# Attention with 8 heads: row maxima turned by one transpose and spread by a mask, sums turned by plain transposes

### What is the reference?

```python
B, T, D = (4, 512, 256)          # run here as 2 batches of 1024 tokens
H, DH, E, SEL = (8, 64, 5, 2)
q = (x @ Wq).reshape(b, t, h, dh).transpose(0, 2, 1, 3)
k = (x @ Wk).reshape(b, t, h, dh).transpose(0, 2, 1, 3)
...
v = jnp.einsum('bthe,btek->bhtk', wv, xv)
scores = jnp.einsum('bhid,bhjd->bhij', q * scale, k)
probs = jax.nn.softmax(scores, axis=-1)
attn = jnp.einsum('bhij,bhjd->bihd', probs, v)
...
out = jnp.einsum('bthe,bthk,ekd->btd', mask_o, attn, Wo)
```

### Which lines change?

The two maxima of a query tile go to fixed columns of a 128-column tile, so that one transpose turns all eight columns. A mask on VectorE then spreads the result over the four query tiles and changes its sign, in place of two copies on ScalarE; the ones that the last score matmul multiplies by now cover four partitions per head. The sums are turned by four transposes in place of matmuls with a selecting matrix, so that VectorE finds the two parts of a sum apart and adds them ahead of the reciprocal.

```diff
-            select = k2.sb("select", [P, 2])
+            less_mask = k2.sb("less_mask", [P, TH])
             peak2 = k2.sb("peak2", [P, 2, TH, 2, 2])
-            peak = k2.sb("peak", [P, 2, TH, 2])
+            peak = k2.sb("peak", [P, 2, P])
...
                 def maxima(u):                       # TensorE
                     j = fill("maxima", u)
                     pe.wait_ge(combined, u + 1)
-                    for h in range(2):
-                        for t in range(TH):
-                            last = nc.tensor.transpose(st_ps[0:1, j, h, t * P:(t + 1) * P], peak[:, u % 2, t, h:h + 1], S.ident[:])
-                    last.then_inc(slot_done, 1)
+                    nc.tensor.transpose(st_ps[:, j, 0, 0:P], peak[:, u % 2, :], S.ident[:]).then_inc(slot_done, 1)
...
                     for t in range(TH):              # TensorE, turn(u)
-                        last = nc.tensor.matmul(st_ps[:, j, 1, t * 2:t * 2 + 2], sumsT[:, t * P:(t + 1) * P], select[:, :],
-                                                start=True, stop=True)
+                        last = nc.tensor.transpose(st_ps[:, j, 1, t * P:(t + 1) * P], sumsT[:, t * P:(t + 1) * P], S.ident[:])
                     last.then_inc(slot_done, 1)
...
-                def maxima(u):                       # ScalarE
-                    j = filled(act, "maxima", u)
-                    if u == 0:
-                        act.wait_ge(less_set, 1)
-                    if u >= 2:
-                        act.wait_ge(slot_done, slot["scores", (u - 1) * C - 1] + 1)
-                    for h in range(2):
-                        last = nc.scalar.activation(less[h * DH:h * DH + 1, u % 2, :], st_ps[0:1, j, h, :], ACT.Copy, scale=-1.0)
-                    last.then_inc(slot_empty[j], 1)
...
-                    nc.vector.memset(one[h * DH:h * DH + 1, :].bitcast(F32), 1.0).then_inc(one_set, 1)
...
+                    nc.vector.memset(one[h * DH:h * DH + TH, :].bitcast(F32), 1.0).then_inc(one_set, 1)
+                nc.vector.scalar_tensor_tensor(out=less_mask[:, :], in0=S.ident[:, 0:TH], scalar=-1.0, in1=S.ident[:, DH:DH + TH],
+                                               op0=ALU.mult, op1=ALU.subtract).then_inc(one_set, 1)
...
-                        nc.vector.tensor_tensor(peak[:, u % 2, :, :], peak2[:, u % 2, :, 0, :], peak2[:, u % 2, :, 1, :], ALU.max)\
-                            .then_inc(combined, 1)
+                        nc.vector.tensor_tensor(peak[:, u % 2, :].rearrange("p (h d) -> p d h", h=2)[:, 0:TH, :], peak2[:, u % 2, :, 0, :],
+                                                peak2[:, u % 2, :, 1, :], ALU.max).then_inc(combined, 1)
+
+                def maxima(u):                       # VectorE
+                    j = filled(dve, "maxima", u)
+                    if u == 0:
+                        dve.wait_ge(one_set, 4)
+                    if u >= 2:
+                        dve.wait_ge(slot_done, slot["scores", (u - 1) * C - 1] + 1)
+                    nc.vector.tensor_tensor(less[:, u % 2, :].rearrange("p (t q) -> p t q", t=TH),
+                                            st_ps[:, j, 0, 0:P].unsqueeze(1).to_broadcast([P, TH, P]),
+                                            less_mask[:, :].unsqueeze(2).to_broadcast([P, TH, P]), ALU.mult).then_inc(slot_empty[j], 1)
...
                 def divide(u):                       # VectorE
                     j = filled(dve, "turn", u)
-                    nc.vector.reciprocal(recip[:, :, :], st_ps[:, j, 1, 0:2 * TH].rearrange("p (t h) -> p t h", h=2)).then_inc(inverted, 1)
+                    parts = st_ps[:, j, 1, :].rearrange("p (t h i n) -> p t h i n", t=TH, h=2, i=2)
+                    nc.vector.tensor_copy(recip[:, :, :], parts[:, :, :, 0, 0]).then_inc(summed_up, 1)
+                    dve.wait_ge(summed_up, 2 * u + 1)
+                    nc.vector.tensor_tensor(recip[:, :, :], recip[:, :, :], parts[:, :, :, 1, 0], ALU.add).then_inc(summed_up, 1)
+                    dve.wait_ge(summed_up, 2 * u + 2)
+                    nc.vector.reciprocal(recip[:, :, :], recip[:, :, :]).then_inc(inverted, 1)
                     dve.wait_ge(inverted, u + 1)
...
                     if rows_at(2 * g + 1) is not None:
                         rows(rows_at(2 * g + 1))
+                    if k == 2 and u + 1 < U:
+                        maxima(u + 1)
                     if k == 1 and u > 0:
                         divide(u - 1)
```

More of the change, by code:

```diff
@@ L1064, in l0_ffn @@
             rpeak = flat[:, 6 * GE:6 * GE + NT * H]
-            (w_in, wv_in, qk_in, logit_done, logit_evac, logit_turned, gate_set, sig_done, gx_done, gx_evac, routed, cleared, less_set,
-             one_set, slot_done, aux_done, aux_empty, hi_set, lo_set, pv, out_evac, added, summed, sums_evac, combined, inverted,
+            (w_in, wv_in, qk_in, logit_done, logit_evac, logit_turned, gate_set, sig_done, gx_done, gx_evac, routed, cleared, peak_clear,
+             one_set, slot_done, aux_done, aux_empty, hi_set, lo_set, pv, out_evac, added, summed, sums_evac, combined, summed_up, inverted,
              v_own, v_done, y_own, y_done) = (
                 k2.sem(n) for n in ("w_in", "wv_in", "qk_in", "logit_done", "logit_evac", "logit_turned", "gate_set", "sig_done", "gx_done",
-                                    "gx_evac", "routed", "cleared", "less_set", "one_set", "slot_done", "aux_done", "aux_empty",
-                                    "hi_set", "lo_set", "pv", "out_evac", "added", "summed", "sums_evac", "combined", "inverted",
+                                    "gx_evac", "routed", "cleared", "peak_clear", "one_set", "slot_done", "aux_done", "aux_empty",
+                                    "hi_set", "lo_set", "pv", "out_evac", "added", "summed", "sums_evac", "combined", "summed_up", "inverted",
                                     "v_own", "v_done", "y_own", "y_done"))
@@ L1333, in _ @@
                     experts(TB + r, st_ps[:, r % 4 // 2, r % 2, :])
-                maxima(0)
                 for p in range(2):
@@ L1349, in _ @@
                             sums(which[0])
-                        elif kind == "maxima":
-                            maxima(*which)
                 outputs(U - 1)
@@ L1360, in _ @@
                 for h in range(2):
-                    nc.vector.memset(one[h * DH:h * DH + 1, :].bitcast(F32), 1.0).then_inc(one_set, 1)
[L1362 to L1365, removed]
+                    nc.vector.memset(one[h * DH:h * DH + TH, :].bitcast(F32), 1.0).then_inc(one_set, 1)
+                nc.vector.scalar_tensor_tensor(out=less_mask[:, :], in0=S.ident[:, 0:TH], scalar=-1.0, in1=S.ident[:, DH:DH + TH],
+                                               op0=ALU.mult, op1=ALU.subtract).then_inc(one_set, 1)
+                dve.wait_ge(peak_clear, 1)
                 dve.wait_ge(gate_set, NT // TOKENS)
@@ L1429, in _ @@
                     rows(r)
+                    if r == ROWS + 1:
+                        maxima(0)
                 choose(1, range(1))
@@ L1498, in _ @@
                 nc.gpsimd.memset(wo[:, CHUNKS - 1, :], 0.0).then_inc(wo_clear, 1)
-                nc.gpsimd.memset(less[:, :, :].bitcast(F32), 0.0).then_inc(less_set, 1)
-                pool.wait_ge(less_set, 1)
+                nc.gpsimd.memset(peak[:, :, :], 0.0).then_inc(peak_clear, 1)
+                pool.wait_ge(peak_clear, 1)
                 for i in (K, Q):
```

### What did one profiled run look like?

How to read it: one execution, slowest core, us unless ns; L and a number is a source line. 1 busy time by engine, 2 the same in 40 slices (tenths; PEclk the granted TensorE clock), 3 DMA queues, 4 the chain that set the end, 5 groups by cost and what they waited for, 6 DMA issues and landing times. The chain is left out here.

```text
span 2232.6 us, 28489 instructions
## 1 busy us (share of the span) xinstructions
PE 1797.5 (81%) x9391; PEld 1137.9 (51%) x9395; DVE 1121.7 (50%) x1767; ACT 804.6 (36%) x1267; POOL 679.1 (30%) x474
## 2 busy tenths in 40 slices
PE   3757899999996896886599947983998996959990
PEld 1424344444445675345367736762443443948880
DVE  5785777677764776472422244556332443540002
ACT  4255344444444454663333333560111222612220
POOL 2311757799861200000011022001222443402215
PEclk9578899999998898897599977995998998559995
DMA  3001000000000000307211114014454885855433
GB/s 117 0 1 33 1 1 1 1 1 1 1 1 21 1 1 1 64 1 287 100 31 33 26 51 166 2 38 163 167 177 174 293 290 210 339 198 152 153 113 115
DMA packets 96935, 196.70 MB, mean 88 GB/s; under 512 B 19014, under 2 KB 59168, under 8 KB 96576
## 3 DMA queue, kind: packets, MB, share of 16 engines
q1 hardware_dynamic: 68704, 121.49, 14.7%
q0 software_dynamic: 21984, 73.55, 10.7%
q10 hardware_dynamic: 6144, 0.31, 0.2%
HBM read 131.61 MB, written 63.70 MB: 87 GB/s over the span
## 5 line engine op out<-in xcount | busy, mean ns | idle before, releaser
L1376 DVE TENSOR_REDUCE peak_l0nb<-aux_ps_l0nb 128x2 f32<-128x1024 f32 x123 | 149.8, 1218 | 104.2 <-PE aux_ps_l0nb L1128 104.1
L1297 ACT ACTIVATE probs_l0nb<-st_ps_l0nb 128x1024 f32<-128x1024 f32 x128 | 124.8, 1024 | 100.6 <-PE st_ps_l0nb L1159 100.5
L2842 PE MATMUL y_ps_l_up<-w_up_l3w,xT_l_up 128*128 x312 | 144.3, 606 | 6.7 <-issue 4.1
L2842 PE MATMUL y_ps_l_gate<-w_gate_l3g,xT_l_gate 128*128 x312 | 142.0, 599 | 0.4 <-issue 0.4
L2842 PE MATMUL y_ps_l_down<-w_down_l3n,xT_l_down 128*128 x624 | 142.0, 381 | 0.0
L1172 PE MATMUL out_ps_l0nb<-probs_l0nb,v_l0nb 128*64 128x512 f32 x512 | 135.2, 618 | 0.0
L2533 POOL DMA_INDIRECT xb_l_gate<-xn_scratch,tokengate_l3w x39 | 37.2, 954 | 286.1 <-issue 195.2
L2842 PEld LDWEIGHTS y_ps_l_down<-w_down_l3n,xT_l_down 128*128 128x128 f32 x624 | 116.4, 192 | 14.5
L1395 DVE TENSOR_TENSOR total_l0nb<-probs_l0nb 128x1024 f32<-128x1024 f32 x64 | 109.4, 1712 | 4.4 <-ACT probs_l0nb L1297 4.4
L2886 DVE COPY yb_l_gate<-y_ps_l_gate 128x1024 f32<-128x1024 f32 x39 | 47.7, 1224 | 104.6 <-PE y_ps_l_gate L2842 104.6
L2886 DVE COPY yb_l_up<-y_ps_l_up 128x1024 f32<-128x1024 f32 x39 | 47.8, 1225 | 101.8 <-PE y_ps_l_up L2842 101.8
(11 more groups left out here) (587 smaller groups left out, 4022.5 us busy)
## 6 DMA issues: line engine op xcount, KB each, us to landing
l_y_gate<-yb_l_gate SPq DMA_DIRECT2D x39, 512.0 KB, 3.2
l_y_up<-yb_l_up SPq DMA_DIRECT2D x39, 512.0 KB, 4.9
w_l2w<-L_ffn_w_dram SPq DMA_DIRECT2D x16, 1024.0 KB, 11.9
w_gate_l3g<-L_w_gateT_dram SPq DMA_DIRECT2D x8, 1024.0 KB, 14.3
w_up_l3w<-L_w_upT_dram SPq DMA_DIRECT2D x8, 1024.0 KB, 12.5
l_inter<-w_gate_l3g SPq DMA_DIRECT2D x16, 512.0 KB, 6.0
w_down_l3n<-L_w_downT_dram SPq DMA_DIRECT2D x8, 1024.0 KB, 10.6
l_y_down<-yb_l_down SPq DMA_DIRECT2D x39, 128.0 KB, 1.7
```

The costliest lines, as they stand in the source:

```text
L1297: nc.scalar.activation(probs[:, p % RING, :, :], st_ps[:, j, :, :], ACT.Exp, scale=DH ** -0.5)\
L1376: nc.vector.tensor_reduce(peak2[:, u % 2, r // 2, r % 2, :], row_banks(number)[0][:, :, :], AX.X, ALU.max).then_inc(aux_empty, 1)
L2842: last = nc.tensor.matmul(y_ps[:, r % 2, n * WIDE:(n + 1) * WIDE], xT[:, r % 2, c * P:(c + 1) * P], w[:, ds(e, 1), c, n * WIDE:(n + 1) * W ...
```

### What were the times without the change?

| What | Value |
|---|---|
| Time, median of 3 runs | 2239.5 us (2237.07 to 2240.58) |
| The profiled execution's own time | 2234.42 us |
| Its span in the profile | 2232.6 us |
| Granted TensorE clock, mean | 0.872 of full speed |
| TensorE busy | 1797.5 us, 81% of the span |
| VectorE busy | 1121.7 us, 50% |
| ScalarE busy | 804.6 us, 36% |
| GpSimd busy | 679.1 us, 30% |

### Did it help?

About level: a run takes 0.4% less time than it did.

| What | Before | After |
|---|---|---|
| Time, median | 2238.42 us (5 runs) | 2229.77 us (5 runs, 2224.72 to 2234.28) |
| Ratio, 95% interval | | 0.996 (0.9943 to 0.9978) |
| The profiled execution's own time | 2234.42 us | 2234.28 us |
| Its span | 2232.6 us | 2232.6 us |
| TensorE busy | 1797.5 us | 1784.4 us |

What follows compares the result with a forecast made beforehand. The prediction took TensorE to set the steady attention loop's pace. It summed 8 x 1.25 + 8 x 0.2 = 11.6 us and little at the loop's start: 2239.5 - 11.5 = 2228 us, range 2217 to 2239 us.

Steps and rivals of the forecast that it cites:

- TensorE's saving, 0.75 us for the maxima and 0.5 us for the sums per half unit: TensorE's turns in the attention loop: one maxima turn replaces eight, four plain sums turns replace eight passes; 1.25 us per half unit.
- VectorE's added work, about 1.1 us per half unit: VectorE in each half unit: spread 0.69 us, copy and add 0.21 us each; about 1.3 us with waits.
- TensorE sets the pace, so 1.25 us arrives in each of the eight first halves of a unit: First halves: TensorE busy 27.34 of 28.00 us, VectorE's added work falls into idle time; 8 x 1.25 us saved.
- 0.2 us arrives in each second half: Second halves: sums' 0.5 us unseen, division's added 0.45 to 0.6 us comes through, leaving about 0.2 of 0.75 us.
- Little at the loop's start: Start of the attention loop: little saving expected beyond the 11.6 us summed over 16 half units.
- The strongest way to slower, the spread landing where TensorE waits: All 16 half units: 1.3 us enters against 0.75 us saved, 9 us slower, 2248 us; slower by over 0.2%: chance 0.09.

### Why was the forecast right in its result and wrong in its steps?

The forecast was 2228 us by 11.5 us saved; 2229.8 us was measured, 8.7 us saved, inside its range. A unit below is the attention of a pair of heads, in two half units of 512 queries; half units are timed from one combination of the maxima (VectorE's 128x8 maximum, one per half unit) to the next.

Main cause of the measured gain, as far as it is shown: the shorter turn of the sums lets the combination of the maxima start ahead of a GpSimd operation instead of behind one in the two early units of the loop, which makes each of them 1.7 us shorter (55.20 to 53.48 us). The four later units gain nothing and become 0.25 us longer each (53.67 to 53.92 us): what TensorE saves on the maxima is waited off behind GpSimd, and what it saves on the sums goes into VectorE's longer division. So the two early units gave 3.4 us, the four later ones took 1.0 us back, and the first half unit (0.8 us), the last one (0.4 us) and the stretch behind it (1.0 us) gave 2.2 us, which makes 4.6 us of the 8.7 by the traces. Where the rest lies stays open: the parts behind the loop, which no edit touches, took between 1546.9 and 1553.8 us in the eight traces. With one part of the change alone the kernel took 2233.7 us (sums) and 2233.8 us (maxima), 3.1 and 2.1 us under the kernel before, so that the times alone do not tell the parts apart; the traces do.

- *TensorE's saving, 0.75 us for the maxima and 0.5 us for the sums per half unit.* Near in size: the maxima's turn fell from 0.96 to 0.26 us. The sums' turn fell from 0.81 to 0.44 us, so 0.37 us in place of 0.5; the forecast had taken the 0.95 us that its matmuls last for the time in which they hold the queue. A unit holds 2.4 us less of TensorE's work. With most of GpSimd's additions and multiplications cut to 2 of 64 columns in both kernels, 2.1 us of that arrived per unit and the changed loop was 14.4 us shorter.
- *VectorE's added work, about 1.1 us per half unit.* Right in size: 683 ns for the spread, 160 and 163 ns for the copy and the addition. That it takes saved time back holds for the copy and the addition only: they leave GpSimd's multiplication of the outputs no sooner behind TensorE's turn (2.60 us against 2.56 before). The spread takes nothing back: with it moved to ScalarE the steady half units stayed the same to 0.05 us and the kernel took 2229.46 us.
- *TensorE sets the pace, so 1.25 us arrives in each of the eight first halves of a unit.* This is the step that failed. TensorE was busy for 98% of the time in a unit, but its few waits tied it to VectorE's row reductions, and these stood behind additions that wait for GpSimd. A first half gained 0.45 us, and that only from the sums: with the maxima part alone its time stayed that of before to 0.03 us (30.05 us).
- *0.2 us arrives in each second half.* Wrong in both directions: 1.26 us in the early units (25.16 to 23.90 us) and a loss of 0.72 us in the later ones (23.62 to 24.34 us). The early gain comes with one wait, seen in VectorE's and GpSimd's timelines. Before the change the combination starts 0.22 us behind the start of GpSimd's addition and lasts until that is over:

```profile
325.36 2.72 DVE L1381 TENSOR_TENSOR peak_l0nb<-peak_l0nb 128x8 f32<-128x8 f32 x1
```

```profile
325.14 2.92 POOL L1495 TENSOR_TENSOR y_l0n<-y_l0n,ytmp_l0nb 128x1280 f32<-128x1280 f32 x1
```

After the change it starts 0.28 us ahead of it, and GpSimd does the waiting (3.84 us in place of 2.92):

```profile
325.69 0.23 DVE L1363 TENSOR_TENSOR peak_l0nb<-peak_l0nb 128x8 f32<-128x8 f32 x1
```

```profile
325.97 3.84 POOL L1496 TENSOR_TENSOR y_l0n<-y_l0n,ytmp_l0nb 128x1280 f32<-128x1280 f32 x1
```

  In the later units of the kernel before that combination already took 0.23 us, so there was nothing to gain; VectorE's additions of the probabilities, earlier by what TensorE had saved, waited longer for GpSimd's operations, and the 64 of them took 123.8 us instead of 109.4.
- *Little at the loop's start.* Too low: in the traces the first half unit gave 0.8 us. The loop's last stretch, from the last combination to the next part's first transpose, gave 1.0 us (38.55 to 37.51 us), which the forecast did not name. Both came with the maxima part alone as well. In both places GpSimd stands idle until a division is done, in the kernel before for 22.9 us up to 293.16 us and for 8.4 us up to 662.66 us.
- *The strongest way to slower, the spread landing where TensorE waits.* It did not happen; with the spread off VectorE the additions waited the longer (1956 ns each in place of 1935), so that its time was one that they would have waited anyway.

That the total came near is luck: gains that were not foreseen (the early units, the loop's ends), and some 4 us that no trace places, stood in for the gain per half unit that did not come.

### What carries over to other kernels?

A busy share of 98% does not make an engine the one that sets the pace: before counting its saved time as won, look at what the work just behind the saving waits for, and whether that is an instruction whose duration varies (here one shape of addition between 1.21 and 3.08 us). Such a spread in one group's durations was here the sign of a second engine in the way; the end of that engine's operation, not the start of the waiting one, was then the time to count from. A change of about half a microsecond was worth 1.7 us here, or nothing, depending on whether it let an instruction start ahead of such an operation or still behind it.

### What did the runs show of the hardware?

- A VectorE addition of two SBUF tiles that starts while a GpSimd tensor operation runs ended 1.07 to 1.17 us behind that operation's end, against 1.21 us in all when it runs free (an addition that started within 0.02 us of GpSimd's operation came out either way). A combination of 128x8 elements took from 0.17 us to 2.74 us in the same way, and ended within 0.05 us of GpSimd's operation. Row reductions from PSUM (1205 to 1228 ns) and the products with one PSUM input (690 to 692 ns) stayed the same in both kernels.
- A GpSimd addition of 128x1024 took 2.35 to 2.40 us when no VectorE addition had started ahead of it and 3.2 us with one ahead of it, so that 0.99 us of extra GpSimd work cost the loop 0.18 us per steady unit where it moved the two apart.
- Eight transposes of one column each hold TensorE's queue for 0.96 us, and four of 128 columns for 0.4 to 0.5 us: about 0.12 us each in both cases.
